# Value parts held as pairs of 32-bit words, negated edges of six tiles kept from the setup, and another start signal for GpSimd, in a graph-attention layer with a feed-forward block

**Profiler page.** How to read it: one execution, slowest core, us unless ns; L and a number is a source line. 1 busy time by engine, 2 the same in 40 slices (tenths; PEclk the granted TensorE clock), 3 DMA queues, 4 the chain that set the end, 5 groups by cost and what they waited for, 6 DMA issues and landing times.

```text
span 990.1 us, 25032 instructions
## 1 busy us (share of the span) xinstructions
PE 868.1 (88%) x10064; PEld 777.6 (79%) x10064; DVE 728.5 (74%) x1052; ACT 596.1 (60%) x464; POOL 156.9 (16%) x91
## 2 busy tenths in 40 slices
PE   2898489888898888988889895889898899999997
PEld 1787489888898888988889885567677678787875
DVE  6543798999999999999999995374763765464643
ACT  1567899888988889788898870265442421212120
POOL 4000111122201222022220213031111000000000
PEclk9899689999999999999999998798877999999999
DMA  7476111011110111101111012532011000000001
GB/s 298 141 247 244 55 44 45 4 44 46 44 45 3 44 46 44 45 3 44 46 44 45 3 45 60 191 128 75 32 33 43 1 1 25 18 21 21 12 32 43
DMA packets 20106, 59.56 MB, mean 60 GB/s; under 512 B 2946, under 2 KB 5602, under 8 KB 16163
## 3 DMA queue, kind: packets, MB, share of 16 engines
q1 hardware_dynamic: 20002, 57.98, 16.5%
HBM read 49.45 MB, written 4.33 MB: 54 GB/s over the span
## 4 chain that ended last, share of the span: by engine, by line
PE 73%; DVE 12%; issue 7%; ACT 4%; DMA 2%; DVEq 1%; ACTq 0%; SPq 0%
PE bank L1379 12%; PE bank L1380 12%; PE bank L1538 9%; PE bank L1551 9%; PE bank L1384 8%; DVE masks L956 5%; PE bank L1387 4%; PE bank L1412 4%; PE bank L1446 3%; PE bank L1322 3%; ACT signs L667 3%; PE bank L1520 2%; PE bank L1456 2%; DVE sums L968 1%; PE bank L1327 1%
## 5 line engine op out<-in xcount | busy, mean ns | idle before, releaser
L667 ACT ACTIVATE signs<-s_bc,s 128x2048 int8<-128x2048 f32 x224 | 427.6, 1989 | 60.6 <-DVE masks L956 57.4
L1379 PE MATMUL bank<-vals,masks 128*128 128x99 bf16 x2560 | 255.5, 210 | 58.4 <-DVE sums L968 42.9
L1379 PEld LDWEIGHTS bank<-vals,masks 128*128 128x128 fp8e4 x2560 | 240.1, 100 | 65.6 <-issue 61.1
L1380 PE MATMUL bank<-vals,masks 128*128 128x99 bf16 x2560 | 255.6, 212 | 0.0
L1380 PEld LDWEIGHTS bank<-vals,masks 128*128 128x128 fp8e4 x2560 | 240.8, 98 | 0.0
L1384 PE MATMUL bank<-vals,masks 128*128 128x198 bf16 x1536 | 206.9, 249 | 0.0
L1387 PE MATMUL bank<-vals,edges 128*128 128x99 bf16 x1536 | 204.8, 206 | 0.0
L956 DVE TENSOR_TENSOR masks<-edges,signs 128x1024 int32<-128x1024 int32 x128 | 180.5, 1420 | 13.7 <-DVE signs L950 4.7
L1387 PEld LDWEIGHTS bank<-vals,edges 128*128 128x128 fp8e4 x1536 | 149.0, 97 | 0.0
L1384 PEld LDWEIGHTS bank<-vals,masks 128*128 128x128 fp8e4 x1536 | 147.9, 96 | 0.3
L797 ACT ACTIVATE h_full<-bank 128x512 f32<-128x512 f32 x64 | 38.3, 598 | 139.3 <-PE bank L1538 134.5
(11 more groups left out here) (192 smaller groups left out, 1269.0 us busy)
## 6 DMA issues: line engine op xcount, KB each, us to landing
adj_stage<-in_adj_dram SPq DMA_DIRECT2D x16, 1024.0 KB, 4.9
s_bc<-s_rows SPq DMA_DIRECT2D x14, 1024.0 KB, 4.9
rows<-in_x_dram SPq DMA_DIRECT2D x4, 1024.0 KB, 11.9
x<-in_x_dram SPq DMA_DIRECT2D x4, 1024.0 KB, 6.2
hq<-rows SPq DMA_DIRECT2D x16, 256.0 KB, 3.1
out_dram<-out_rows SPq DMA_DIRECT2D x16, 256.0 KB, 2.0
stage<-in_L_ffn_Win_dram SPq DMA_DIRECT2D x5, 512.0 KB, 3.5
stage<-in_L_ffn_Wout_dram SPq DMA_DIRECT2D x5, 512.0 KB, 3.4
```

The costliest lines, as they stand in the source:

```text
L667: nc.scalar.activation(signs[:, j % SIGNS, :], s1_bc[i][:], ACT.Sign, bias=s12[:, j, bass.ds(H + h, 1)]).then_inc(signs_act, 1)
L1379: mm(below, neg, flat_slot(vals[i], 2 * j), start=first, stop=last, skip_group_check=True)
L1380: m = mm(above, masks[:, j % RING, 1, n].bitcast(F8), flat_slot(vals[i], 2 * j + 1), start=False, stop=last, skip_group_check=True)
```

**Old kernel.**

| what | value |
|---|---|
| median of 3 runs | 994.52 us (993.08 to 994.99) |
| the profiled execution's own time | 991.98 us |
| its span in the profile | 990.1 us |
| mean granted TensorE clock | 0.944 |
| busy over the span: PE, DVE, ACT, POOL | 868.1, 728.5, 596.1, 156.9 us |
| ACT signs (L667), one | 1989 ns, 224 of them in 427.6 us of busy time |
| DVE emptying of a bank (L968), one | 556 ns, 128 of them in 62.6 us |
| first matmul of head 0, about; last bank of head 15, about | 111 us; 610 us |
| chain that ended last: PE, DVE, issue, ACT | 73%, 12%, 7%, 4% |

**Computes.**

```python
seq = (x @ W_seq).reshape(N, H, DH)
score1 = jnp.einsum('nhd,d->hn', seq, a1)
score2 = jnp.einsum('nhd,d->hn', seq, a2)
scores = jax.nn.leaky_relu(score1[:, :, None] + score2[:, None, :], negative_slope=0.2)
scores = scores + (1.0 - adj)[None, :, :] * MASK_VAL
hidden = jnp.einsum('hij,jhd->ihd', jax.nn.softmax(scores, axis=-1), seq).reshape(N, 512)
hidden = jax.nn.elu(hidden @ W_out + b_out)
```

**Modification.**

- A value is a pair of 32-bit words. GpSimd writes the weighted fp32 value into the first word. Its upper 16 bits are the first bf16 part as they stand. VectorE subtracts that part from the word and writes the rest into the second word, whose upper half is the second part, and then writes the third part into the second word's lower half. Three 16-bit halves in a row (indices 1, 2, 3 of 4) are the moving operand. Column order in PSUM becomes feature by part, so the three parts of a sum are adjacent when L968 adds them.
- The slots with negated values are gone. The weights of above are negated once for the six tiles of groups 1, 4 and 7, and ScalarE makes a second, negated fp8 copy of those tiles' edges in the setup. The number of matmuls and of their columns stays.
- VectorE's two sign tiles are 3 and 11 instead of 1 and 10, and are made one group earlier in its order.
- GpSimd starts scaling a past head when VectorE has cut group 2 of the next head (just before it empties the banks), and not when TensorE has passed bank 0 of the last group. Weighing the values of head h waits until TensorE is done with head h - 2, whose buffer they take.
- The setup's loops over tiles on SyncE and ScalarE are unrolled, and a reload of the adjacency staging buffer also waits for the negated copy.

```diff
-    SIGN_ON_DVE = (1, 10)
+    SIGN_ON_DVE = (3, 11)
...
-        vals = [place(f"vals{i}", [P, SLOTS, PART, DV], BF16) for i in range(2)]
-        weighted = place("weighted", [P, T, 2, DV])
-        residue = place("residue", [P, T, 2, DV])
+        vals = [place(f"vals{i}", [P, T, 2, DV, 2]) for i in range(2)]
...
+        minus_edges = place("minus_edges", [P, N_EDGE, N], I8)
...
+        def part(words, which):
+
+            return words.bitcast(BF16)[..., (1, 3, 2)[which]]
+
...
-                weighted[:, :, :, 0:DH], seq[:, :, bass.ds(DH * h, DH)].unsqueeze(2).to_broadcast([P, T, 2, DH]),
+                vals[i][:, :, :, 0:DH, 0], seq[:, :, bass.ds(DH * h, DH)].unsqueeze(2).to_broadcast([P, T, 2, DH]),
...
-            def last_group_started(h):
-                pool.wait_ge(bank_passed, BANKS * (GROUPS_FREE + NG * h + NG - 1) + 1)
-
-            def weigh_ahead(h):
-                pool.wait_ge(vals_ready, h)
-                weigh(nc.gpsimd, h)
+            def emptying_starts(h):
+                pool.wait_ge(pos_cut, N_POS * (h + 1) + up_to(pos_groups, GROUPS_AHEAD - 1))
+
+            def weigh_ahead(h, i):
+                pool.wait_ge(bank_passed, BANKS * (GROUPS_FREE + NG * (h - 1)))
+                weigh(nc.gpsimd, h, i)
...
+                if 2 * tp + i in edge_tiles:
+                    nc.scalar.activation(minus_edges[:, edge_tiles.index(2 * tp + i), :], adj_stage[:, i, :],
+                                         ACT.Copy, scale=MINUS_EDGE).then_inc(minus_ready, 1)
...
-                v = vals[i][:, 0:2 * T]
-                w = weighted[:].rearrange("p t s d -> p (t s) d")
-                r = residue[:].rearrange("p t s d -> p (t s) d")
+                words, rest = vals[i][..., 0], vals[i][..., 1]
                 dve.wait_ge(weighted_ready, 2 * (h + 1))
-                nc.vector.tensor_copy(v[:, :, 0, :], w).then_inc(dve_step, 1)
+                nc.vector.tensor_tensor(rest, words, part(vals[i], 0), ALU.subtract).then_inc(dve_step, 1)
                 dve.wait_ge(dve_step, base + 1)
-                nc.vector.tensor_tensor(r, w, v[:, :, 0, :], ALU.subtract).then_inc(dve_step, 1)
-                dve.wait_ge(dve_step, base + 2)
-                nc.vector.tensor_copy(v[:, :, 1, :], r).then_inc(dve_step, 1)
-                dve.wait_ge(dve_step, base + 3)
-                nc.vector.tensor_tensor(v[:, :, 2, :], r, v[:, :, 1, :], ALU.subtract).then_inc(dve_step, 1)
-                dve.wait_ge(dve_step, base + 4)
-                over_zero = v.rearrange("p (g f) a d -> p g f (a d)", f=2 * GROUP)[:, EDGE_FIRST:NG:EDGE_STEP, 1:2 * GROUP:2, :]
-                minus = vals[i][:, 2 * T:SLOTS].rearrange("p (g f) a d -> p g f (a d)", f=GROUP)
-                nc.vector.tensor_scalar(minus, over_zero, -1.0, None, ALU.mult).then_inc(vals_ready, 1)
+                nc.vector.tensor_tensor(part(vals[i], 2), rest, part(vals[i], 1), ALU.subtract).then_inc(vals_ready, 1)
...
+                if g + 1 < NG:
+                    cut_signs(h, i, g + 1)
...
-                        psum[b][:, 0:2 * Q_PER_BANK * SIDE].rearrange("p (g a d) -> p g d a", a=PART, d=DV),
+                        psum[b][:, 0:2 * Q_PER_BANK * SIDE].rearrange("p (g d a) -> p g d a", a=PART, d=DV),
...
+            turned = weight[:].rearrange("p (g f) h s -> p g (f h) s", f=GROUP)[:, EDGE_FIRST:NG:EDGE_STEP, :, 1]
+            nc.vector.tensor_scalar(turned, turned, -1.0, None, ALU.mult).then_inc(weights_turned, 1)
...
-            def flat_slot(v, slot):
-                return v[:, slot].rearrange("p a d -> p (a d)")
+            def side(i, j, s):
+                return vals[i][:, j, s].bitcast(BF16)[:, :, 1:4]
...
-                                mm(below, neg, flat_slot(vals[i], 2 * j), start=first, stop=last, skip_group_check=True)
-                                m = mm(above, masks[:, j % RING, 1, n].bitcast(F8), flat_slot(vals[i], 2 * j + 1), start=False,
+                                mm(below, neg, side(i, j, 0), start=first, stop=last, skip_group_check=True)
+                                m = mm(above, masks[:, j % RING, 1, n].bitcast(F8), side(i, j, 1), start=False,
                                        stop=last, skip_group_check=True)
...
-                                mm(both.rearrange("p (s c) -> p s c", s=2), neg,
-                                   vals[i][:, 2 * j:minus + 1:minus - 2 * j].rearrange("p s a d -> p s (a d)"),
+                                mm(both, neg, vals[i][:, j].bitcast(BF16).rearrange("p s d a -> p (s d) a")[:, :, 1:4],
                                    start=first, stop=last, skip_group_check=True)
-                                m = mm(above, edges[:, j, n].bitcast(F8), flat_slot(vals[i], 2 * j + 1), start=False, stop=last,
-                                       skip_group_check=True)
+                                m = mm(above, minus_edges[:, edge_tiles.index(j), n].bitcast(F8), side(i, j, 1), start=False,
+                                       stop=last, skip_group_check=True)
```

More of the change, by code:

```diff
@@ L46, in gat_ffn @@
     EDGE = 8.0
+    MINUS_EDGE = -120.0
     DV = DH + 1
@@ L70, in gat_ffn @@
     N_POS, N_EDGE = len(pos_groups), len(edge_tiles)
-    SLOTS = 2 * T + N_EDGE
     def up_to(tiles, j):
@@ L122, in gat_ffn @@
         s1_bc = [place(f"s1_bc{i}", [P, N]) for i in range(2)]
-        vals = [place(f"vals{i}", [P, SLOTS, PART, DV], BF16) for i in range(2)]
-        weighted = place("weighted", [P, T, 2, DV])
-        residue = place("residue", [P, T, 2, DV])
+        vals = [place(f"vals{i}", [P, T, 2, DV, 2]) for i in range(2)]
+        SMALL_AT = at[0]
         sums = [place(f"sums{i}", [P, T, 2, DV]) for i in range(2)]
@@ L129, in gat_ffn @@
         rden = place("rden", [P, T])
+        SMALL_END = at[0]
         scale_n = [place(f"scale_n{i}", [P, T, 2]) for i in range(2)]
-        SMALL_AT = at[0]
+        minus_edges = place("minus_edges", [P, N_EDGE, N], I8)
         SIGNS_AT = SETUP_AT
@@ L138, in gat_ffn @@
         VALS_AT = S1_AT + 2 * 4 * N
-        WEIGHTED_AT = VALS_AT + 2 * -(-2 * SLOTS * SIDE // 32) * 32
         w_seq_sb = place("w_seq_sb", [P, KD, D], F32, SIGNS_AT)
@@ L142, in gat_ffn @@
         adj_stage = place("adj_stage", [P, 2, N], F32, MASKS_AT)
+        w_seq_hi = place("w_seq_hi", [P, KD, D], F32R, MASKS_AT + 2 * 4 * N)
+        w_seq_lo = place("w_seq_lo", [P, KD, D], F32R, MASKS_AT + 2 * 4 * N + 4 * KD * D)
         wa_prod = place("wa_prod", [P, 2, KD, D], F32, S1_AT)
@@ L147, in gat_ffn @@
         xn_lo = [place(f"xn_lo{i}", [P, KD, P], F32R) for i in range(2)]
[L148 to L151, removed]
+        assert at[0] <= SMALL_AT
         at[0] = SMALL_AT
@@ L161, in gat_ffn @@
         shifted = place("shifted", [P, 3, T, H])
+        assert at[0] <= SMALL_END
         HALF = KR * CT
@@ L314, in gat_ffn @@
         edges_ready = sem("edges_ready")
+        minus_ready = sem("minus_ready")
         smax_ready = sem("smax_ready")
@@ L318, in gat_ffn @@
         weights_ready = sem("weights_ready")
+        weights_turned = sem("weights_turned")
         signs_act = sem("signs_act")
@@ L417, in _ @@
             load_x(3)
-            with sp.Fori(1, T // 2) as tp:
+            for tp in range(1, T // 2):
                 for i in range(2):
                     sp.wait_ge(edges_ready, 2 * tp + i - 1)
+                    if 2 * tp + i - 2 in edge_tiles:
+                        sp.wait_ge(minus_ready, up_to(edge_tiles, 2 * tp + i - 2))
                     sp.sem_inc(sp_passed_waits)
-                    sp.dma_start(adj_stage[:, i, :], adj_view[bass.ds(2 * tp + i, 1)].rearrange("a p n -> (a p) n"))\
+                    sp.dma_start(adj_stage[:, i, :], adj_view[2 * tp + i])\
                         .then_inc(adj_in[i], 16)
@@ L517, in gat_ffn, with weigh @@
         ENT_ROOT_AT = 4
-        def weigh(engine, h):
+        def part(words, which):
+            return words.bitcast(BF16)[..., (1, 3, 2)[which]]
+        def weigh(engine, h, i):
             wt = weight[:, :, bass.ds(h, 1), :].rearrange("p t a s -> p t (a s)")
             engine.tensor_tensor(
-                weighted[:, :, :, 0:DH], seq[:, :, bass.ds(DH * h, DH)].unsqueeze(2).to_broadcast([P, T, 2, DH]),
+                vals[i][:, :, :, 0:DH, 0], seq[:, :, bass.ds(DH * h, DH)].unsqueeze(2).to_broadcast([P, T, 2, DH]),
                 wt.unsqueeze(3).to_broadcast([P, T, 2, DH]), ALU.mult).then_inc(weighted_ready, 1)
-            engine.tensor_copy(weighted[:, :, :, DH], wt).then_inc(weighted_ready, 1)
+            engine.tensor_copy(vals[i][:, :, :, DH, 0], wt).then_inc(weighted_ready, 1)
         @block.gpsimd
@@ L559, in lo_piece @@
                     .then_inc(w_lo_ready, 1)
-            def last_group_started(h):
-                pool.wait_ge(bank_passed, BANKS * (GROUPS_FREE + NG * h + NG - 1) + 1)
-            def weigh_ahead(h):
-                pool.wait_ge(vals_ready, h)
-                weigh(nc.gpsimd, h)
+            def emptying_starts(h):
```

(61 more changed lines are left out.)

**Predicted.** TensorE was to set the pace at 27.8 us a head, with VectorE and ScalarE close; 994.5 us less 50 us over the heads plus 1 us of setup gave 945.5 us, predicted as 946 us, range 936 to 964 us.

**Effect.** Run time went up by 8.8%.

The changed kernel takes 1080.79 us (median; 1079.58 to 1084.01) beside 993.8 us of the kernel before in the same runs: a ratio of 1.0882, 95% interval 1.0851 to 1.0913. It is 87 us slower, where 48 us faster was forecast. The profiled execution has a span of 1079.1 us.

A forecast was written before the change was run, and what follows sets the result against it.

The forecast's parts named there:

- TensorE at 26.5 us a head: In the 16 heads, TensorE never held up: 387 matmuls in 20 us, 26.5 us a head at full clock.
- The adverse case: TensorE reads three halves of every four more slowly: matmuls 30% longer, head 34.5 us, kernel about 1045 us; slower: 0.05.
- the 27.8 us: Time per head after the change: TensorE's 26.5 us plus about 1.3 us of catching up.
- 1.3 us of catching up: At the change of heads: GpSimd's weighing still runs into the first masks after the emptying, about 1.3 us lost.
- the 31.4 us of the forecast: Time a head takes before the change, from 2568 matmuls in 160 us at 512 a head.
- The sum: Over the heads: 15.5 times 3.6 us, 56 us less, of which 6 us left for head 0 and waits.
- the setup: Six added ScalarE copies of about 1.9 us, most in idle time under the projection; counted as 1 us.
- VectorE's cut of the values: In each head two casts and the negation go: 0.71, 0.70 and 0.48 us, together 1.9 us.

**Why the prediction was wrong.**

**The main cause.** The prediction took the cost of a matmul from its column count, which did not change, and so kept TensorE at 26.5 us a head. That is the step that failed. The count stayed, the rate did not: the changed kernel needs 35.0 us a head. Reading the moving operand as three 16-bit halves in every four made a 99-column matmul cost 59 ns instead of 45. With this read alone put into the kernel before, that kernel went from 996.22 to 1077.98 us; with the packed read alone put back into the changed kernel, it took 968.27 us. So the read cost 112.5 us in the changed kernel (1080.79 - 968.27) and 81.8 us in the old one, where TensorE also waits for emptied banks, and the rest of the change by itself saved 2.5%, 28 us.

**What in the read costs.** Seven ways to read the moving operand were run, and one rule fits them to within a few per cent of a head: a run of odd length pays for about one more column, as if 16-bit columns were taken in pairs that do not reach over a break. A head, away from the loop's jump, took 27.82 us packed, 35.00 us with 20064 runs of three, 31.68 us with 12160 runs of five and 29.28 us with 6688 runs of nine. With 30400 runs of two it took 27.54 us, at either alignment to the 32-bit word. That is 0.33 to 0.43 ns for an odd run, by which of these heads are set against each other. The clock granted in those stretches was 1.00, the upper level of 2.4 GHz, where one column takes 0.42 ns. A run of three is thus about as dear as four columns: the layout pays for nearly 132 columns instead of 99. The pairing itself is inferred from the times, those of two, five and nine from one run each. Even lengths above two were not tried.

The Trainium skill (SBUF — State Buffer, in the section Door 1: The DMA port swizzle) says that reads run at full rate with at least two consecutive accesses to a 16-byte line, so that bf16 may be strided up to 8 elements. Six of every eight halves of a line were used here, and the head still went from 27.82 us with packed values to 35.00 us; the measurement decides, and that rule does not see the length of a run. For the gap alone it is nearly right: three halves in each 16 bytes instead of six cost 0.69 us a head more (35.69 us).

**The adverse case was named, priced well and judged too unlikely.** The prediction gave as the strongest way to the other side that three halves of every four are read more slowly, with 34.5 us a head at matmuls 30% longer. The measured matmul is 31% longer (59 to 45 ns) and the head 35.00 us. The kernel took 1081 instead of 1045 us mainly because the jump of the loop was left out (25 us, below), and because of 0.5 us more in each head (8 us) and a setup 5 us longer than counted; smaller terms went either way. So the mechanism that decided was on record with its price, and the chance of 5% for a slower kernel was too low. No row of the kernel before shows a moving operand in short runs, so nothing in the profile bore out that the rate would hold. An access pattern that the trace has never shown is an unknown price, not a price of zero.

**What the rest of the change was worth.** The reasons for the gain were right in kind. VectorE got out of the way: the mask operation before the emptying took 1.22 us instead of 2.00, because GpSimd started later. With packed values every second head takes 27.82 us, the 27.8 us that the prediction had for all of them, but the agreement is partly luck. The forecast was 26.5 us of TensorE's own pace and 1.3 us of catching up. The 26.5 us came from 387 matmuls in a stretch of 20 us, and in it 65 were of the wide kind with 198 columns (17%), where a head has 96 in 512 (19%). The steps of a whole head make 27.2 us, and 0.6 us were lost besides. The starting point was off too: 2568 matmuls in 160 us make 31.9 us a head and not the 31.4 us of the forecast, and the emptyings followed each other after 31.14 us. From there 27.8 us is a saving of 3.3 us a head, where 3.6 us were counted.

**A term left out: the jump of TensorE's loop.** A pass of the loop holds two heads. At its end TensorE stands for 2.4 to 2.9 us with no engine to wait for, and after five of the seven jumps it then runs for 2 to 6 us at a lower granted clock. In the changed kernel (windows: busy of TensorE, weight loads, VectorE, ScalarE, GpSimd; clock):

```profile
339.00:341.00 2.00, 0.62 (x11) 0.65 (x12) 1.67 (x4) 0.00 (x0) 1.18 (x2) 1.00 0.03 8
341.00:343.00 2.00, 2.00 (x29) 2.00 (x26) 1.73 (x2) 0.41 (x1) 0.00 (x0) 0.51 0.00 0
343.00:345.00 2.00, 2.00 (x30) 2.00 (x28) 0.72 (x1) 2.00 (x2) 0.00 (x0) 0.63 0.00 0
```

The first matmul after this jump, at 340.38 us, follows 2.87 us of idle time with no releaser; just behind it the granted clock is 0.51, about the lower of the two levels. A head with the jump takes 38.55 us on average instead of 35.00, 3.55 us more, seven times. Where the clock stayed at 1.00 (after the jumps that end at 414.26 and 560.46 us) it was 2.9 and 2.6 us more, about the idle time alone.

What TensorE stands for can be read from the transfers. From 337 to 341 us the changed kernel moved nothing but this (queue, packets, MB, share of the DMA engines):

```profile
q8 instruction: 2, 0.03, 2.9%
```

These are two packets of instructions, one as TensorE stops and one as it goes on. Both kernels have such packets at all seven jumps and none at the other eight changes of heads. So the wait goes with fetching instructions after the jump back. No run without the loop was made.

In the kernel before TensorE waited about as long at every change of heads, jump or not, for VectorE to empty bank 0, so the jump hid behind that wait (here a change without the jump, then one with it):

```profile
331.62 0.20 PE L1379 MATMUL bank<-vals,masks 128*128 128x99 bf16 x1 [2.68 <-DVE sums L968]
...
362.88 0.20 PE L1379 MATMUL bank<-vals,masks 128*128 128x99 bf16 x1 [3.12 <-DVE sums L968]
```

With packed values the jump costs 2.8 us seven times (30.58 instead of 27.82 us), 19 us. The profile names VectorE's emptying for that wait too, but not rightly:

```profile
174.04 3.90 DVE L979 TENSOR_REDUCE sums<-bank 128x132 f32<-128x396 f32 x8
178.33 0.20 PE L1393 MATMUL bank<-vals,masks 128*128 128x99 bf16 x1 [2.71 <-DVE sums L979]
```

Emptying one bank takes 0.56 us, so the first bank was free 3.7 us before the matmul that needed it; and at the seven changes without the jump that follow, TensorE does not wait for the banks. The 19 us are most of the distance between the 968 us measured with the packed read and the 946 us forecast. The sum counted the wait for the banks as recoverable at all 15 changes of heads; at seven of them a second wait of the same length lay under it.

**A term mis-sized: the setup.** The six negated copies on ScalarE, about 1.9 us each, were counted as 1 us in all, because most were to lie in its idle time. The last tile of the projection is copied out at 100.48 us instead of 95.14, and the first matmul of the heads comes at 117.60 us instead of 111.50, 6.1 us later. By the rows the copies do not fit into ScalarE's idle time, since ScalarE also makes the copies of the turned inputs that the next projection waits for, and in the end nothing is left to hide the last two behind:

```profile
98.68 1.90 ACT L647 ACTIVATE minus_edges<-adj_stage 128x2048 int8<-128x2048 f32 x1
100.48 0.59 ACT L652 ACTIVATE seq<-bank 128x512 f32<-128x512 f32 x1
100.96 1.91 ACT L644 ACTIVATE edges<-adj_stage 128x2048 int8<-128x2048 f32 x1
102.76 1.91 ACT L647 ACTIVATE minus_edges<-adj_stage 128x2048 int8<-128x2048 f32 x1
```

No run left the copies out alone, so the 6.1 us are those of the whole changed setup.

**A term mis-sized, off the path: VectorE's cut of the values.** It was to fall by 1.9 us, from 4.4 to 2.5 us. The first subtraction takes 1.25 us as before; the one that writes 16-bit halves at steps of 8 bytes into words that it reads takes 2.53 us instead of 1.26. So the cut takes 3.8 us. It cost nothing here, because VectorE was waiting for TensorE. Why it doubles was not tried.

**What to carry to other kernels.**

Before giving a matmul's moving operand an interleaved layout, count the runs and look at their length: in these runs an odd run of 16-bit columns cost about as much as the next even one, so three in four was paid nearly as four, while two in four cost nothing that the heads show. When a wait is to be removed, ask what else happens at the same place: a loop's jump that hides under a wait comes out when the wait goes, at times with a stretch at the lower clock behind it. And test a layout by itself, in the old kernel, before building the cheaper producer that it allows.

**What the hardware showed that was not expected.**

- An odd run of 16-bit columns in the moving operand costs 0.33 to 0.43 ns more (runs of three, five and nine); a run of two costs nothing at either alignment (27.54 us a head at both).
- The jump of a loop of 1024 matmuls holds TensorE for 2.4 to 2.9 us in the changed kernel, with packets of the instruction queue beside it. The granted clock then fell to about 0.5 after five of seven jumps. The length of the idle time does not tell which: it fell after 2.51 us (at 191.75 us) and stayed at 1.00 after 2.70 us (at 414.26 us). In the kernel before, idle for 2.7 to 4.0 us at these places, it likewise fell after some changes (144.48, 176.91, 393.36, 425.42, 456.95 us) and stayed at 1.00 after the others.
- GpSimd's operations are faster when VectorE reads PSUM beside them than when it runs mask operations: scaling 1.98 us instead of 2.43, adding the sides 1.09 instead of 1.85, weighing 1.93 instead of 2.91. VectorE's small den product is held instead: 1.25 us instead of 0.21, and it ends at 379.01 us, just after GpSimd's weighing ends at 378.97. The Trainium skill (SBUF — State Buffer, Who interferes with whom) says that a VectorE operation with two inputs in SBUF contends with GpSimd's reads and a reduction does not; these rows agree.
